# Splitting the score computation and moving transfers between queues in a two-layer graph kernel

### Which function is being tuned?

```python
# N = 8192, D = 128; x (N, D) f32, adj (N, N) int32 of zeros and ones
h = jnp.maximum(_layernorm(x), 0.0)
h1, h2 = h @ a[:d], h @ a[d:]                       # the scores
e = leaky_relu(h1 + h2.T, negative_slope=0.01)
x = x + softmax(where(adj > 0, e, NEG_BIG), axis=1) @ h
h = jnp.maximum(_layernorm(x), 0.0)
x = x + (adj == 1) @ (h @ w1) + (adj == 2) @ (h @ w2) + (adj == 3) @ (h @ w3) + bias
```

### What was edited?

- Of the 16 chunks of scores, six (2, 5, 7, 10, 13, 15) are computed on DVE: one multiplication of 4 tiles by both halves of a (a broadcast row, loaded by POOL into the unused half of `rise`), and one sum over the features. TensorE does ten. DVE reads those out in six copies near the end, not in two for each chunk as they come.
- The load of ScalarE's table for Exp moves up, to just behind the last square root.
- The heads are written by ScalarE, one activation for each tile beside the one that scales the tile in place. The first group of eight is cut in parts of 2, 2 and 4 tiles; the tails follow the same parts, and TensorE's first three units wait for one part each.
- Loads of x (`fetch`), of the row `rise` (`rise_for`), stores of finished rows (`keep_rows`) and of partial sums (`keep_part`) are issued by ScalarE, in its program order, and no longer by POOL at fixed places between its loads of adj.
- POOL's running total waits for ScalarE itself and not for TensorE. The mean of h and the scale of the weights are computed later in column 0.

```diff
+BY_DVE = (2, 5, 7, 10, 13, 15)
+PARTS = [slice(0, 2), slice(2, 4), slice(4, LC)] + [slice(g * LC, (g + 1) * LC) for g in range(1, NLC)]
...
+        across = rise[:, 1, 0:2 * D].rearrange("p (k d) -> p k d", k=2)
+        product = tmp[:, :, :].rearrange("p (k t) d -> p k t d", k=2)
...
-                def weigh_values(g):
+                def weigh_values(q):
                     act.wait_ge(scaled0, 1)
-                    act.wait_ge(totalled, g + 1)
-                    for t in range(g * LC, (g + 1) * LC):
+                    act.wait_ge(totalled, PARTS[q].start // LC + 1)
+                    for t in range(PARTS[q].start, PARTS[q].stop):
+                        nc.scalar.activation(ef[:, t, 0, :], h[:, t, :], ACT.Copy, scale=srcs[:, t:t + 1]
+                                             ).then_inc(headed, 1)
                         nc.scalar.activation(h[:, t, :], h[:, t, :], ACT.Copy, scale=srcs[:, t:t + 1]
                                              ).then_inc(weighted, 1)
 
+                def fetch(i):
+                    if i:
+                        act.wait_ge(normed, i * TB)
+                        act.wait_ge(x_out, i * 16)
+                    act.sem_inc(act_step, 1)
+                    act.dma_start(xin[:, :, :], xt[i]).then_inc(x_in, 16)
...
+                def keep_rows(i):
+                    act.wait_ge(fin, (i + 1) * FIN)
+                    act.sem_inc(act_step, 1)
+                    act.dma_start(x1t[i], xin[:, :, :]).then_inc(x_out, 16)
...
+                for q in range(1, len(PARTS)):
+                    weigh_values(q)
+                    if q == 3:
+                        rise_for(1)
+                for i in range(1, NB):
+                    if i > 1:
+                        partial(i - 1)
+                        keep_part(i - 1)
+                    if i + 1 < NB:
+                        rise_for(i + 1)
+                    keep_rows(i - 1)
+                    root(i - 1)
+                    norm(i - 1)
+                    fetch(i)
+                    copy(i - 1)
+                    heads(i - 1)
...
-                for g in range(NLC):
-                    pool.wait_ge(weighted, (g + 1) * LC)
-                    nc.gpsimd.tensor_copy(ef[:, span(g), 0, :], h[:, span(g), :]).then_inc(headed, 1)
...
-                for n in range(32, NU):
-                    i, pos = (n - CHORE_A) // UB - 1, (n - CHORE_A) % UB
-                    if i >= 0 and pos == 0:
-                        keep(i)
-                    i, pos = (n - CHORE_B) // UB - 1, (n - CHORE_B) % UB
-                    if i >= 0 and pos == 0:
-                        fetch(i + 1)
+                for n in range(KEPT, NU):
+                    load(n)
...
+                def dot(k):
+                    at, m = k * CH, BY_DVE.index(k)
+                    dve.wait_ge(normed0, at + CH)
+                    dve.wait_ge(across_in, 16)
...
+                    nc.vector.tensor_tensor(product, h[:, at:at + CH, 0:D].unsqueeze(1).to_broadcast([P, 2, CH, D]),
+                                            across.unsqueeze(2).to_broadcast([P, 2, CH, D]), ALU.mult
+                                            ).then_inc(multiplied, 1)
+                    dve.wait_ge(multiplied, m + 1)
+                    nc.vector.reduce_sum(hc[:, :, at:at + CH], product, AX).then_inc(dotted, 1)
...
-                    if c >= 3:
-                        for k in range((c - 3) * KC, (c - 2) * KC):
-                            take(k)
-                dve.wait_ge(taken, NCH)
+                    if c >= 4:
+                        dot(BY_DVE[c - 4])
+                dve.wait_ge(scored, NPE - 1)
+                for first, last in PE_RUNS[:-1]:
+                    take(first, last)
+                dot(BY_DVE[-1])
+                dve.wait_ge(scored, NPE)
+                take(*PE_RUNS[-1])
...
                 for n in range(NU):
                     i, pos, p = UNITS[n]
-                    if i == 0 and n % 4 == 1:
-                        value_tails(n // 4)
                     masks(n)
+                    if n < 2:
+                        value_tails(n + 1)
+                    elif i == 0 and n % 4 == 2 and n // 4 + 1 < NLC:
+                        value_tails(n // 4 + 3)
```

More of the change, by code:

```diff
@@ L37 @@
 NLC = NT // LC
+BY_DVE = (2, 5, 7, 10, 13, 15)
+BY_PE = [k for k in range(NCH) if k not in BY_DVE]
+NPE = len(BY_PE)
+PARTS = [slice(0, 2), slice(2, 4), slice(4, LC)] + [slice(g * LC, (g + 1) * LC) for g in range(1, NLC)]
+PE_RUNS = [(0, 1), (3, 4), (6, 6), (8, 9), (11, 12), (14, 14)]
 EPS = 1e-5
@@ L750, in fast_layers @@
         var0, std0, rstd0, shift0 = (ph.sb(n, [P, NT]) for n in ("var0", "std0", "rstd0", "shift0"))
-        h1c, h2c, nh2, z, srise, off, src, srcs = (
-            ph.sb(n, [P, NT]) for n in ("h1c", "h2c", "nh2", "z", "srise", "off", "src", "srcs"))
+        hc = ph.sb("hc", [P, 2, NT])
+        h1c, h2c = hc[:, 0, :], hc[:, 1, :]
+        nh2, z, srise, off, src, srcs = (
+            ph.sb(n, [P, NT]) for n in ("nh2", "z", "srise", "off", "src", "srcs"))
         grown, lifted, head = (ph.sb(n, [P, 2, NT]) for n in ("grown", "lifted", "head"))
@@ L778, in fast_layers @@
         made, loaded = ph.sem("made"), slots("loaded", NLC)
[L779 to L782, removed]
+        counted0, averaged0, biased0, rooted0, inverted0, shifted0, normed0 = named(
+            "counted0", "averaged0", "biased0", "rooted0", "inverted0", "shifted0", "normed0")
+        multiplied, dotted, turned0, hT_ready0, scored, taken, wide_one, totalled, meant, mean_out = named(
+            "multiplied", "dotted", "turned0", "hT_ready0", "scored", "taken", "wide_one", "totalled", "meant", "mean_out")
         ended0, crossed, spread, topped0, bounded, exped, paired, risen, rise_out, rowed, rowed_out, warmed = named(
@@ L790, in fast_layers @@
             "summed_up", "moved", "flipped", "summed", "stored", "judged", "reduced")
-        x_in, x_out, w_in, b_in, rise_in, rows_in, part_kept, part_in = (
-            ph.pool_dma_sem(n) for n in ("x_in", "x_out", "w_in", "b_in", "rise_in", "rows_in", "part_kept", "part_in"))
+        x_in, x_out, rise_in, part_kept = named("x_in", "x_out", "rise_in", "part_kept")
+        w_in, b_in, rows_in, part_in = (ph.pool_dma_sem(n) for n in ("w_in", "b_in", "rows_in", "part_in"))
         xt = x.rearrange("(i t p) d -> i p t d", p=P, t=TB)
@@ L911, in heads @@
                     act.wait_ge(scaled, 5)
-                    act.wait_ge(tailed, NLC)
+                    act.wait_ge(tailed, len(PARTS))
                     for k in range(2):
@@ L917, in heads, with rise_for, keep_part @@
                                              ACT.Copy, scale=scale[:, 0:1]).then_inc(upper, 1)
-                def weigh_values(g):
+                def weigh_values(q):
                     act.wait_ge(scaled0, 1)
-                    act.wait_ge(totalled, g + 1)
-                    for t in range(g * LC, (g + 1) * LC):
+                    act.wait_ge(totalled, PARTS[q].start // LC + 1)
+                    for t in range(PARTS[q].start, PARTS[q].stop):
+                        nc.scalar.activation(ef[:, t, 0, :], h[:, t, :], ACT.Copy, scale=srcs[:, t:t + 1]
+                                             ).then_inc(headed, 1)
                         nc.scalar.activation(h[:, t, :], h[:, t, :], ACT.Copy, scale=srcs[:, t:t + 1]
                                              ).then_inc(weighted, 1)
+                def fetch(i):
[4 more added lines that the diff above has]
+                    act.dma_start(xin[:, :, :], xt[i]).then_inc(x_in, 16)
+                def rise_for(i):
+                    if i > 1:
+                        act.wait_ge(masks_ready, 2 * UB * (i - 1) + 1)
+                    else:
+                        act.wait_ge(rowed_out, 16)
+                    act.sem_inc(act_step, 1)
+                    act.dma_start(rise[:, i % 2, :], flat[i * WB:(i + 1) * WB].partition_broadcast(P)
+                                  ).then_inc(rise_in, 16)
+                def keep_rows(i):
+                    act.wait_ge(fin, (i + 1) * FIN)
+                    act.sem_inc(act_step, 1)
+                    act.dma_start(x1t[i], xin[:, :, :]).then_inc(x_out, 16)
+                def keep_part(i):
+                    act.wait_ge(part_out, 2 * i)
+                    act.sem_inc(act_step, 1)
+                    act.dma_start(part_row[i], part[:, :, :]).then_inc(part_kept, 16)
+                fetch(0)
                 for c in range(NLC + 2):
@@ L929, in _ @@
                         nc.scalar.activation(std0[:, span(c)], var0[:, span(c)], ACT.Sqrt).then_inc(rooted0, 1)
+                    if c == NLC - 1:
+                        nc.scalar.activation(warm[:, :], std0[:, 0:1], ACT.Exp, scale=0.0).then_inc(warmed, 1)
                     if 1 <= c <= NLC:
@@ L936, in _ @@
                         for k in range((c - 2) * KC, (c - 1) * KC):
[L937 to L941, removed]
```

(86 more changed lines are left out.)

54 lines of the change are left out of this document (11 added, 43 removed).

### What did one profiled run look like?

The page is one execution under the profiler, slowest core; times in us unless marked ns, Lnnn a source line. Parts: engine busy times, 40 slices in busy tenths (PEclk is TensorE's granted clock), DMA queues, the critical chain, the costliest instruction groups (busy, mean ns, idle before and its releaser), DMA issues.

```text
span 1291.5 us, 33495 instructions
## 1 busy us (share of the span) xinstructions
PE 1229.9 (95%) x14800; PEld 982.5 (76%) x14800; DVE 927.7 (72%) x1291; ACT 115.7 (9%) x278; POOL 200.2 (16%) x321
## 2 busy tenths in 40 slices
PE   4869989979999999999999999999999999999997
PEld 3868989978998988888888888888788654444443
DVE  6389999859789778877977797778767544563322
ACT  5560001001000100100010001000000100000000
POOL 4654112112112111211111111100000000000000
PEclk9999999999999999999999999999999999999999
DMA  9999999999999999999998888761100291963412
GB/s 193 107 125 195 166 166 167 196 180 167 210 155 153 167 151 147 166 145 126 95 135 104 87 81 117 78 64 51 35 27 10 106 339 60 354 265 130 150 45 68
DMA packets 91366, 176.92 MB, mean 137 GB/s; under 512 B 8576, under 2 KB 25024, under 8 KB 91216
## 3 DMA queue, kind: packets, MB, share of 16 engines
q0 software_dynamic: 43264, 90.79, 59.0%
q1 hardware_dynamic: 39504, 79.74, 17.8%
q10 hardware_dynamic: 8448, 4.20, 1.1%
HBM read 326.17 MB, written 49.84 MB: 291 GB/s over the span
## 4 chain that ended last, share of the span: by engine, by line
PE 74%; DMA 12%; SPq 7%; issue 3%; DVE 3%; POOL 1%; ACT 0%; POOLq 0%; DVEq 0%
PE fp_bank L1415 18%; PE fp_bank L1387 14%; PE fp_bank L1367 14%; PE fp_bank L1365 13%; PE fp_bank L1369 13%; SPq L844 7%; DMA fp_a<-in_adjG 4%; DMA fp_xin<-in_x 3%; DMA x_scratch<-fp_xin 3%; DMA a_scratch<-fp_a 2%; DVE fp_seen L1120 1%; PE fp_bank L1405 1%; DVE fp_both L1100 1%; PE fp_bank L1441 1%; POOL fp_a L997 0%
## 5 line engine op out<-in xcount | busy, mean ns | idle before, releaser
L1100 DVE SCALAR_TENSOR_TENSOR fp_both<-fp_rise,fp_ranks,fp_a 128x1024 f32<-128x1024 f32 x512 | 638.9, 1296 | 155.6 <-issue 154.6
L1365 PE MATMUL fp_bank<-fp_ef,fp_both 128*128 128x129 f16 x4096 | 716.9, 220 | 23.7 <-DVE fp_both L1100 14.8
L1367 PE MATMUL fp_bank<-fp_ef,fp_both 128*128 128x129 f16 x4096 | 717.3, 223 | 0.0
L1369 PE MATMUL fp_bank<-fp_ef,fp_both 128*128 128x129 f16 x4096 | 716.7, 219 | 0.0
L1365 PEld LDWEIGHTS fp_bank<-fp_ef,fp_both 128*128 128x128 f16 x4096 | 397.9, 97 | 39.1 <-issue 25.8
L1367 PEld LDWEIGHTS fp_bank<-fp_ef,fp_both 128*128 128x128 f16 x4096 | 400.1, 98 | 13.1
L1369 PEld LDWEIGHTS fp_bank<-fp_ef,fp_both 128*128 128x128 f16 x4096 | 409.1, 100 | 0.0
L997 POOL DMA_DIRECT2D fp_a<-in_adjG x256 | 135.9, 534 | 630.9 <-PE fp_bank L1387 263.5
L1387 PE MATMUL fp_bank<-fp_a,fp_values 128*128 128x512 fp8e4 x896 | 211.6, 379 | 0.0
L1415 PE MATMUL fp_bank<-fp_a,fp_values 128*128 128x512 fp8e4 x832 | 184.5, 381 | 0.0
L1415 PEld LDWEIGHTS fp_bank<-fp_a,fp_values 128*128 128x128 f16 x832 | 81.5, 98 | 95.1 <-issue 1.2
(11 more groups left out here) (115 smaller groups left out, 389.0 us busy)
## 6 DMA issues: line engine op xcount, KB each, us to landing
fp_a<-in_adjG POOLq DMA_DIRECT2D x256, 256.0 KB, 29.9
a_scratch<-fp_a SPq DMA_DIRECT2D x144, 256.0 KB, 27.2
fp_a<-a_scratch SPq DMA_DIRECT2D x52, 512.0 KB, 6.3
fp_both<-a_scratch SPq DMA_DIRECT2D x20, 512.0 KB, 6.2
fp_values<-in_x SPq DMA_DIRECT2D x8, 512.0 KB, 7.2
fp_xin<-in_x POOLq DMA_DIRECT2D x8, 512.0 KB, 12.1
x_scratch<-fp_xin POOLq DMA_DIRECT2D x8, 512.0 KB, 18.5
fp_ef<-x_scratch POOLq DMA_DIRECT2D x2, 2048.0 KB, 17.7
```

Of the source, the lines that this page charges most:

```text
L1100: nc.vector.scalar_tensor_tensor(out=both[:, n % MASKS, jj, :, :].rearrange("p w k -> p (w k)").bitcast(F32), in0=rise[:, i % 2, :], scala ...
L1365: nc.tensor.matmul(acc(i, t), hi, ef[:, j, 0, :], start=fresh, stop=False, skip_group_check=True)
L1367: nc.tensor.matmul(acc(i, t), hi, ef[:, j, 1, :], start=False, stop=False, skip_group_check=True)
L1369: last = nc.tensor.matmul(acc(i, t), lo, ef[:, j, 0, :], start=False, stop=False, skip_group_check=True)
```

### How fast was the old version?

| What | Before |
|---|---|
| time, median of 3 (lowest to highest) | 1291.11 us (1291.02 to 1291.17) |
| profiled execution: its own time / its span | 1293.33 us / 1291.5 us |
| PE busy | 1229.9 us (95%) |
| DVE busy | 927.7 us (72%) |
| POOL busy | 200.2 us (16%) |
| ACT busy | 115.7 us (9%) |
| POOL's queue (software), share of 16 DMA engines | 59.0% |
| SP's queue (hardware), share of 16 DMA engines | 17.8% |

### Faster or slower?

Change in run time: -1.6%.

| What | Before | After |
|---|---|---|
| time, median (lowest to highest) | 1291.14 us (1291.02 to 1291.65) | 1271.74 us (1270.02 to 1272.37) |
| profiled execution: its own time / its span | 1293.33 / 1291.5 us | 1272.37 / 1269.2 us |
| PE busy | 1229.9 us | 1215.7 us |
| DVE busy | 927.7 us | 934.6 us |
| POOL busy / ACT busy | 200.2 / 115.7 us | 165.5 / 131.0 us |

The ratio of the times is 0.9843, with a 95% interval of 0.983 to 0.9856: 1.6% faster, 19.4 us by the medians. The two traces stand 22.3 us apart. Two things make up the difference. The profiled execution of before was itself 2.2 us over its median, and that of after 0.6 us. And the time outside the span grew: it is 1293.33 - 1291.5 = 1.8 us before and 1272.37 - 1269.2 = 3.2 us after.

A forecast was written before the change was run, and what follows sets the result against it. The prediction took TensorE's scores, a serial chain to the first mask, then a nearly always busy TensorE with one large hole as bounds. Terms 12 + 4 + 9 + 1 = 26 us off 1291.1 gave 1265 us, between 1256 and 1277.

The forecast's parts named there:

- The scores end some 12 us earlier: Scores stage at the start: 24 of 64 tiles leave TensorE, so the scores end some 12 us earlier.
- TensorE is the limit and sheds 17 us: Scores stage: TensorE's transposes and products take 45.3 us; moving 24 of 64 tiles off it removes 3/8, or 17 us.
- DVE's new 15 us: Scores stage: DVE gets six multiplications and six sums at 1.22 us each, 15 us, partly on its path to the last shift.
- The serial chain from scores to the first mask is unchanged: Between the last score copy at 62.13 us and the first mask at 71.06 us: expected unchanged.
- The smaller first groups are worth 4 us: First real matmul: needs one mask pair and two tiles of tails, not eight; about 4 us more gained.
- The hole of 9.3 us closes: TensorE's mask wait behind a load of x: closes with x on ScalarE's queue, not behind twelve adj loads; 9.3 us.
- Small waits in column 0 give 1 us: Early in column 0: small waits go away, perhaps 1 us.
- The other side: Every column's projection: ScalarE awaits x's store, TensorE stalls, masks starve; seven 5 us stops plus another hole, about 1300 us; slower: 5%.

### Why was the prediction right, and which terms were mis-sized?

The main cause of the gain is twofold. First, TensorE begins its multiplications with the attention masks 10.55 us earlier (at 66.75 us, not 77.30), and then gains 2.5 us more in column 0, the first of the eight blocks of output rows. Second, a hole of 9.3 us at 281 to 290 us is closed, where DVE waited 9.1 us for the rows of x. Both are shown by runs. With only the transfers moved to ScalarE, the kernel before took 1283.0 us against 1291.95, its first mask matmul where it was. With all scores on TensorE again, the changed kernel took 1278.8 us, and with the heads (the upper f16 halves of the features) made by POOL in groups of eight tiles again, 1282.3 us, both against 1271.7.

The forecast was 1265 us, with a range of 1256 to 1277, and 1271.74 was measured. Its sum was 12 + 4 + 9 + 1 = 26 us. The traces give 6.4 for the scores, 0.8 for the serial chain behind them, 3.4 for the first groups, 9.3 for the hole and 2.5 for column 0, 22.3 us in all without rounding, and the medians 19.4. That the total is nearer than its terms is in part luck: the scores fell short by 5.6 us, and 2.3 us came back where 1 us or nothing was forecast.

- *The scores end some 12 us earlier.* This is the term that was mis-sized: they ended 6.4 us earlier. The step behind it, that TensorE is the limit and sheds 17 us, held only until another engine was the limit. TensorE shed 16.4 us and was done with its scores 8.8 us earlier (at 53.27 us, not 62.09), but it waited longer for normalised tiles, and DVE ended last. In the kernel before, ScalarE normalised the last eight tiles here:

```profile
49.60 3.17 ACT L933 ACTIVATE fp_values<-fp_values,fp_shift,fp_rstd 128x128 f32<-128x128 f32 x8
```

  That is up to 52.77 us. Only 9.6 us lay between there and the end of the scores, so a gain of 12 us needed earlier tiles too, and the last one came at 49.17 us, only 3.6 us earlier. Between 10 and 45 us of the changed kernel DVE is busy for 33.47 of 35 us, as the windows show (us, then busy us and count for PE, PEld, DVE, ACT, POOL; clock, DMA share, GB/s), with all scores on TensorE below:

```profile
10.00:45.00 35.00, 20.79 (x92) 18.63 (x92) 33.47 (x144) 27.25 (x71) 26.02 (x33) 1.00 1.10 157
```
```profile
10.00:45.00 35.00, 27.04 (x128) 25.94 (x128) 23.79 (x138) 28.84 (x75) 25.37 (x33) 1.00 1.11 158
```

  From 20 us on, ScalarE waits 5.1 us for DVE in the changed kernel (2.5, 1.8 and 0.7 us), and with all scores on TensorE none for DVE but 3.2 us for TensorE; the last tile comes at 49.17 and at 49.50 us. So one limit took the other's place. With DVE's multiplication for the scores done twice, the last tile and the scores came 2.6 us later, so DVE stands on that path. At the end, DVE reads out nine of TensorE's chunks before it multiplies its own last one, at 52.01 us, 2.8 us after the last tile was ready, and this multiplication takes 2.56 us and not 1.22 beside POOL's running total. The prediction had priced DVE's new 15 us rightly (16.0 measured), but not put them in order with what DVE already did.
- *The serial chain from scores to the first mask is unchanged.* Nearly: it took 8.0 us (55.91 to 63.87), against 8.8 before, where its first operation took 1.00 us beside a sum on POOL and now takes 0.30.
- *The smaller first groups are worth 4 us.* From the first mask's start to the first matmul it was 6.24 us and is 2.88: 3.4 us, but mostly not for the reason given, which was that TensorE waits for the tails (the lower f16 halves) of two tiles and not of eight. The tails of eight took 1.22 us. The other 2.2 us come from the first pair of masks, 4.95 us before and 2.78 now; before, they took 3.28 and 1.74 us (the median of the first five masks is 1.27), beside POOL's copy of the heads and two sums of POOL right behind it. The copy began 0.1 us ahead of the first mask:

```profile
70.96 1.07 POOL L1037 CAST fp_ef<-fp_values 128x1032 f16<-128x1032 f32 x1
```

  Writing the heads on ScalarE in small groups was also worth more than its own size. The run with the heads back on POOL lost 7.9 us at the first matmul, because POOL reaches the heads only behind its loads of adj, at about 71 us whether the scores end at 62 or at 56 us. Without this part the earlier scores would have brought 2.7 us. The gains of the three parts taken singly (8.9 us for the transfers, 7.0 for the split and 10.5 for the heads) don't add up to 19.4, for the last two need each other; and some 2.4 of the 7.0 us are a DVE operation that happened to fall beside a sum on POOL in the run without the split.
- *The hole of 9.3 us closes.* Right, to 0.1 us. The reason given, that x no longer stands behind twelve loads of adj on POOL's queue, isn't needed for it. On POOL's own queue, with the two transfers eight units earlier in the program, the hole closed as well: 1284.5 us. Before the change the store is issued at 207.9 us, though ScalarE, with the transfers alone moved, could issue it at 179.4 after the same column, and on POOL's queue the store and the load took 35.3 and 40.4 us. Whether another queue at the old place would have closed it too wasn't tried; at 30.0 and 29.5 us, the longest landings on ScalarE's queue, both would by an estimate have been in by about 268 us, and the rows were wanted at 277.
- *Small waits in column 0 give 1 us.* It was 2.5 us: TensorE's waits of 2.0 us for tails and 1.1 for masks in this column are gone. With the heads back on POOL the column was slow again (97.5 us from the first matmul, against 94.4).
- *The other side: ScalarE's wait for the store before it copies the transposed rows.* It didn't come to pass, by no wide margin. ScalarE issued the load at 195.94 us, when the first store had landed, and TensorE's transposes were ready 5.1 us after that:

```profile
195.94 0.39 ACTq L940 DMA_DIRECT2D fp_xin<-in_x  x1
201.41 1.08 ACT L915 ACTIVATE fp_hT<-fp_bank 128x512 f32<-128x512 f32 x2 [10.08 <-PE fp_bank L1424]
```

  Of the 10.08 us that ScalarE stood idle, 4.6 were for the store. The loads of adj landed more slowly (a median of 36.0 us, not 29.9), and no mask waited for one; all columns behind the second take as long as before to 0.1 us.
- *Put at nothing: the start.* ScalarE issues the load of the first rows of x at 0.8 us, beside the first loads of the tiles, and DVE's first statistics start at 6.28 us, not at 5.24. With the transfers alone moved they start at 6.51. What this 1 us costs the changed kernel, no run shows.
- *Outside the span.* The time beyond the span is 2.9 to 3.2 us in the profiled executions of the changed kernel and its four variants, and 1.6 to 1.8 us in those of the kernel before and its two. These 1.3 us are a part of the miss. The changed kernels have one more input, the row of a; whether that is the reason wasn't tried.

The Trainium skill, page "SBUF — State Buffer", section on SBUF's two separate sides, has DVE and GpSimd share one pair of ports as an exclusive lock that an instruction holds as a whole; on DVE's side this holds for an instruction with two SBUF inputs or in a two-port mode. The traces agree: DVE operations of 0.22, 0.25 and 1.22 us took 2.66, 2.48 and 3.62 us, each beginning up to 0.45 us ahead of a 2.18 us sum on POOL and ending 0.03 and 0.06 us (the small ones) or 1.1 us (the multiplication) behind it. That page also says that whichever starts first gets the pair. By the starts in the records DVE was first in all three, and yet it ended last; what a record's start marks may be the reason, and no run here tells.

The Trainium skill, page "DMA: Bandwidth & Descriptors", section on queues, rings and completion order, has each DMA engine go round robin between queues, packet by packet. By that rule a transfer on a queue of its own isn't behind all those of another, and the traces fit: the first store of x took 29.6 us at most on ScalarE's queue (issued at 166.29 us, the load that waits for it at 195.94) and 35.3 us on POOL's. The row `rise` gained more, with a median of 12.9 us for 25.4. These transfers were issued at other times too, so the queue's own share isn't measured.

### What carries over to other kernels?

Before work is moved off the engine that limits a stage, add up what the receiving engine already does in that stage, in its program order: here it was busy for 33.5 of 35 us, and the scores came 6.4 us earlier, not 12. A transfer that is late is often issued late; look at when its data were ready and where it stands in the issuing program before blaming its queue: here eight units earlier on the same queue closed the hole. And when a value is made earlier, check that the next engine's program reaches its use earlier too: POOL came to the heads at 71 us whatever the scores did.

### What did the runs show of the hardware that was not expected?

- Small DVE operations (2x2 to 128x64 elements, 0.2 us alone) took 2.5 to 2.8 us beside a GpSimd sum of 2.2 us. Since POOL's last two sums stand behind loads of adj that wait for earlier ones to land (51.3 and 62.2 us after; 51.7 and 61.2 before), a small shift of DVE's serial chain can win or lose up to 2.4 us. So 1.26 us saved on ScalarE, with the table load put back to its old place, bought 0.2 us at the first matmul, and scores that ended 2.6 us later, with DVE's multiplication done twice, cost 4.5 us. One more stands in the middle of the changed kernel's first stage, where ScalarE waited 2.5 us for its result:

```profile
27.32 2.81 DVE L1256 SCALAR_TENSOR_TENSOR fp_shift<-fp_mv,fp_rstd 128x8 f32<-128x8 f32 x1
```
- Median landings on ScalarE's queue are longer than on POOL's for x (26.6 and 12.1 us for the load, 26.7 and 18.5 for the store), though the worst are shorter (29.5 and 40.4, 30.0 and 41.4). The issues stand at other times in the two kernels, so this doesn't compare the queues alone. The page of before, and that of after:

```profile
fp_a<-in_adjG POOLq DMA_DIRECT2D x256, 256.0 KB, 29.9
...
fp_xin<-in_x POOLq DMA_DIRECT2D x8, 512.0 KB, 12.1
x_scratch<-fp_xin POOLq DMA_DIRECT2D x8, 512.0 KB, 18.5
```

```profile
fp_a<-in_adjG POOLq DMA_DIRECT2D x256, 256.0 KB, 36.0
a_scratch<-fp_a SPq DMA_DIRECT2D x144, 256.0 KB, 30.0
...
fp_xin<-in_x ACTq DMA_DIRECT2D x8, 512.0 KB, 26.6
x_scratch<-fp_xin ACTq DMA_DIRECT2D x8, 512.0 KB, 26.7
```
